# Causal softmax attention: scores of two heads at once on row halves of TensorE, masks on GpSimd and VectorE

### Which function is being tuned?

```python
def _L0_attn_b_ref(x, Wq, bq, Wk, bk, Wv, bv, Wo, bo):
    N_Q, N_KV = (16, 4)
    B, T, C = x.shape                       # 4, 1024, 256
    g, d = N_Q // N_KV, C // N_Q            # 4, 16
    q = _rope((x @ Wq + bq).reshape(B, T, N_Q, d).transpose(0, 2, 1, 3))
    k = _rope((x @ Wk + bk).reshape(B, T, N_KV, d).transpose(0, 2, 1, 3))
    v = (x @ Wv + bv).reshape(B, T, N_KV, d).transpose(0, 2, 1, 3)
    qg = q.reshape(B, N_KV, g, T, d)
    scores = jnp.einsum('bhgnd,bhsd->bhns', qg, k) / sqrt(d)   # summed over g
    mask = jnp.tril(jnp.ones((T, T), dtype=bool))
    att = jax.nn.softmax(jnp.where(mask, scores, -jnp.inf), axis=-1)
    y = jnp.einsum('bhns,bhsd->bhnd', att, v)
    return y.transpose(0, 2, 1, 3).reshape(B, T, C // g) @ Wo + bo
```

### What does the change do?

Keys of two heads are placed together, head h on row half h, as the queries already are, so there are four key placements instead of eight. The scores of two heads are then two matmuls of 64 rows each, one on the upper and one on the lower row half, into two banks, in `max_pair` and `exp_pair`. The mask matmuls are gone: the maxima of diagonal pieces are taken by VectorE in one instruction that adds a mask from SBUF and takes the maximum, and GpSimd sets the masked exponentials to zero after ScalarE has written them. The schedule is rewritten in steps of pairs, and in "Z" the wait for the maxima stands behind the placement.

```diff
-MAX_PIECES = [[(h, i, s0, min(s0 + SPAN, (i + 1) * P)) for h in (HP * p, HP * p + 1) for i in range(f * ST, (f + 1) * ST)
-               for s0 in range(0, (i + 1) * P, SPAN)] for f, p in UNITS]
+MAX_PIECES = [[(h, i, s0, min(s0 + SPAN, (i + 1) * P)) for i in range(f * ST, (f + 1) * ST) for s0 in range(0, (i + 1) * P, SPAN)
+               for h in (HP * p, HP * p + 1)] for f, p in UNITS]
 
 PIECES = [(u, h, j, max(j * P, f * SPAN), (f + 1) * SPAN) for u, (f, p) in enumerate(UNITS) for j in range((f + 1) * ST)
           for h in (HP * p, HP * p + 1)]
 NE = len(PIECES)
 FIRST_OF = [min(m for m in range(NE) if PIECES[m][0] == u) for u in range(len(UNITS))]
 LAST_OF = [max(m for m in range(NE) if PIECES[m][0] == u) for u in range(len(UNITS))]
+NPAIRS = NE // HP
 QUAD = 4
 NQUADS = NE // QUAD
-RING, LAG = 3 * QUAD, 5
+RING = 3 * QUAD
...
+SECOND_HIGH_AT = 0
+BIAS_AT, ROOTS_AT = 8, 16
+WEIGHED_AT, COUNTED_AT = 19, 20
...
-    steps[-1] += [("V", 0, 0)] + [("K", 0, h) for h in range(2)] + [("Q", 0, 0)] + [("K", 0, h) for h in range(2, 4)] + maxima[0]
-    steps[-1] += [("Q", 0, 1), ("P", 1, 0), ("Z", 0, 0), ("P", 1, 1)]
-    spread(maxima[1], 0, 4)
-    spread([("K", 1, 0), ("K", 1, 1), ("Q", 1, 0)], 3, 5)
-    steps[5] += [("Z", 0, 1)]
-    spread(maxima[2], 5, 14)
-    steps[8] += [("V", 1, 0)]
-    spread([("K", 1, 2), ("K", 1, 3), ("Q", 1, 1)], 11, 14)
-    steps[14] += [("Z", 1, 0)]
-    spread(maxima[3], 15, 29)
-    steps[30] += [("Z", 1, 1)]
-    steps[24] += [("Y", 0, p) for p in range(HP)]
-    steps[26] += [("U", 0, 0)]
+    steps[-1] += [("V", 0, 0), ("K", 0, 0), ("Q", 0, 0)] + [slot for pair in maxima[0] for slot in pair]
+    steps[-1] += [("K", 0, 1), ("Q", 0, 1), ("P", 1, 0), ("Z", 0, 0), ("P", 1, 1)]
+    spread(maxima[1], 0, 3)
+    steps[3] += [("Z", 0, 1)] + [(kind, 1, p) for p in range(HP) for kind in "KQ"]
+    spread(maxima[2], 4, 8)
+    steps[7] += [("Z", 1, 0), ("V", 1, 0)]
+    spread(maxima[3], 8, 14)
+    steps[14] += [("Z", 1, 1)]
+    steps[12] += [("Y", 0, p) for p in range(HP)]
+    steps[13] += [("U", 0, 0)]
     for i in range(2):
-        steps[28 + 2 * i] += [("O", 0, i)]
+        steps[14 + i] += [("O", 0, i)]
         steps[WEIGHED_AT] += [("W", 0, i)]
-    steps[41] += [("Y", 1, 0)]
-    steps[NE] += [("Y", 1, 1), ("U", 1, 0)] + [("O", 1, i) for i in range(2)] + [("W", 1, i) for i in range(2)]
+    steps[21] += [("Y", 1, 0)]
...
-        self.later = sb("later", [P, P], BF16)
-        self.earlier = sb("earlier", [P, P], BF16)
+        self.later = sb("later", [P, SPAN])
...
-        kT = sb("kT", [P, NKV, S], F32R)
+        kT = sb("kT", [P, HP, S], F32R)
+        max_scrap = sb("max_scrap", [P, 2, SPAN], BF16)
...
-                nc.vector.tensor_reduce(w.part_max[:, h, i, s0 // SPAN:s0 // SPAN + 1], ps_f[SLOT_NO[slot] % NBANKS][:, 0:s1 - s0],
-                                        AX.X, ALU.max).then_inc(ring_dve, 1)
+                dst, src = w.part_max[:, h, i, s0 // SPAN:s0 // SPAN + 1], ps_f[SLOT_NO[slot] % NBANKS][:, 0:s1 - s0]
+                if s1 == (i + 1) * P:
+                    earlier = [slot for slot in DIAGONAL_MAXIMA[:DIAGONAL_MAXIMA.index((u, n))] if slot[1] % HP == n % HP]
+                    if earlier:
+
+                        dve.wait_ge(ring_dve, taken_before(("M", *earlier[-1]), False) + 1)
+                    nc.vector.tensor_tensor_reduce(max_scrap[:, h % HP, 0:s1 - s0], src, w.later[:, SPAN - (s1 - s0):SPAN], 1.0, -3e38,
+                                                   ALU.add, ALU.max, dst).then_inc(ring_dve, 1)
+                else:
+                    nc.vector.tensor_reduce(dst, src, AX.X, ALU.max).then_inc(ring_dve, 1)
...
+            def mask(m):
+
+                pool.wait_ge(exp_done, m + 1)
+                block = probs[:, m % RING, 0:P]
+                nc.gpsimd.affine_select(out=block, in_=block, compare_op=ALU.is_ge, fill=0.0, base=0, pattern=[[1, P]],
+                                        channel_multiplier=-1).then_inc(masked, 1)
+
             w.root(pool, 1)
             router.clear(pool)
             pool.wait_ge(w.weights_in, w.WEIGHTS * 16)
             rotate_second_half()
-            add_bias(0)
-            add_bias(1)
-            for i in range(2):
-                router.root(pool, i)
-                router.weigh(pool, i)
+            for t in range(NPAIRS):
+                if t == BIAS_AT:
+                    add_bias(0)
+                    add_bias(1)
+                if t == ROOTS_AT:
+                    for i in range(2):
+                        router.root(pool, i)
+                        router.weigh(pool, i)
+                for m in range(HP * t, HP * t + HP):
+                    if DIAGONAL[m]:
+                        mask(m)
...
-                    h, i, s0, s1 = MAX_PIECES[u][n]
-                    f, p = UNITS[u]
-                    if n == 0:
-                        pe.wait_ge(ring_act, taken_before(("Q", f, p), True) + 1)
-                    diagonal = s1 == (i + 1) * P
-                    last = nc.tensor.matmul(dst[:, 0:s1 - s0], qT_front[:, p, i * P:(i + 1) * P], kT[:, h, s0:s1],
-                                            start=True, stop=not diagonal)
-                    if diagonal:
-                        last = nc.tensor.matmul(dst[:, s1 - s0 - P:s1 - s0], w.ident_b[:, :], w.later[:, :], start=False, stop=True)
                 if kind == "Z":
+                    place(dst, b, half_rows(a), False)
                     pe.wait_ge(max_step, 2 * (UNITS.index((a, b)) + 1))
-                    place(dst, b, half_rows(a), False)
                     for i in range(ST):
                         last = nc.tensor.matmul(dst[:, i * P:(i + 1) * P], w.minus_max[:, a * ST + i, b, :], w.ident_r[:, :],
                                                 start=False, stop=i == ST - 1)
...
+            def max_pair(u, n):
+
+                _, i, s0, s1 = MAX_PIECES[u][n]
+                f, p = UNITS[u]
+                if n == 0:
+                    pe.wait_ge(ring_act, taken_before(("Q", f, p), True) + 1)
+                banks = [bank_of(("M", u, n + k)) for k in range(HP)]
+                for k, dst in enumerate(banks):
+                    rows = slice(k * PART, (k + 1) * PART)
+                    last = nc.tensor.matmul(dst[:, 0:s1 - s0], qT_front[rows, p, i * P:(i + 1) * P], kT[rows, p, s0:s1], start=True, stop=True)
+                last.then_inc(ring_filled, HP)
...
-            def exp_piece(m):
-                u, h, j, n0, n1 = PIECES[m]
+            def exp_pair(t):
+                first = HP * t
+                u, _, j, n0, n1 = PIECES[first]
                 f, p = UNITS[u]
-                if m == FIRST_OF[u]:
+                if first == FIRST_OF[u]:
                     pe.wait_ge(ring_act, taken_before(("Z", f, p), True) + 1)
-                if m >= SCORE_BANKS:
-                    pe.wait_ge(exp_done, m - SCORE_BANKS + 1)
-                dst = ps_b[m % SCORE_BANKS]
-                diagonal = n0 == j * P
-                last = nc.tensor.matmul(dst[:, 0:n1 - n0], kT[:, h, j * P:(j + 1) * P], qT[:, p, n0:n1], start=True, stop=not diagonal)
-                if diagonal:
-                    last = nc.tensor.matmul(dst[:, 0:P], w.ident_b[:, :], w.earlier[:, :], start=False, stop=True)
-                last.then_inc(scores_ready, 1)
+                if t:
+                    pe.wait_ge(exp_done, first + HP - SCORE_BANKS)
+                for k in range(HP):
+                    rows = slice(k * PART, (k + 1) * PART)
+                    last = nc.tensor.matmul(ps_b[(first + k) % SCORE_BANKS][:, 0:n1 - n0], kT[rows, p, j * P:(j + 1) * P], qT[rows, p, n0:n1],
+                                            start=True, stop=True)
+                last.then_inc(scores_ready, HP)
...
+                if DIAGONAL[first + QUAD - 1]:
+                    pe.wait_ge(masked, sum(DIAGONAL[:first + QUAD]))
...
-                if m >= LAG and m % QUAD == LAG % QUAD:
-                    value_quad(m // QUAD - 1)
+                if 0 <= t < NPAIRS:
+                    exp_pair(t)
+                    if t % 2 and t >= 3:
+                        value_quad(t // 2 - 1)
...
-            sel[k, HP + h, 0, [up + e, up + PART - DA + e]] = 1
-            sel[k, HP + h, 1, up + DA + e] = 1
-        key_ones[up + MAX_ROW:up + MAX_ROW + 2, h % HP] = 1
+            sel[k, HP + h // HP, 0, [up + e, up + PART - DA + e]] = 1
+            sel[k, HP + h // HP, 1, up + DA + e] = 1
+        key_ones[up + MAX_ROW:up + MAX_ROW + 2, 0] = 1
```

More of the change, by code:

```diff
@@ L1508 @@
 LAST_OF = [max(m for m in range(NE) if PIECES[m][0] == u) for u in range(len(UNITS))]
+NPAIRS = NE // HP
 QUAD = 4
 NQUADS = NE // QUAD
-RING, LAG = 3 * QUAD, 5
+RING = 3 * QUAD
 SCORE_BANKS = 3
-SECOND_HIGH_AT = 2
-WEIGHED_AT, COUNTED_AT = 37, 39
+DIAGONAL_MAXIMA = [(u, n) for u, pieces in enumerate(MAX_PIECES) for n, (_, i, _, s1) in enumerate(pieces) if s1 == (i + 1) * P]
+DIAGONAL = [n0 == j * P for _, _, j, n0, _ in PIECES]
+SECOND_HIGH_AT = 0
```

(97 more changed lines are left out.)

2 lines of the change are left out of this document (removed).

### What did one profiled run look like?

One profiled execution on the slowest core, in us unless ns is written; L12 is line 12 of the kernel. 1 busy time (PEld: TensorE's weight loads), 2 busy tenths in 40 slices (PEclk: granted clock), 3 DMA queues, 4 the chain that ended last, 5 costly groups with the idle time before them and its releaser, 6 DMA issues.

```text
span 363.4 us, 6358 instructions; the slowest of 8 cores (362.5 to 363.4 us)
## 1 busy us (share of the span) xinstructions
PE 348.8 (96%) x2150; PEld 259.8 (71%) x2150; DVE 260.4 (72%) x627; ACT 208.1 (57%) x446; POOL 173.9 (48%) x182
## 2 busy tenths in 40 slices
PE   8999999999999999999999999999899899989986
PEld 7877877777778878878777767766765575655655
DVE  3796886687687687686786798887855585763763
ACT  1797776467655475676466576284233546464553
POOL 4368476547756447476547777566110700030520
PEclk9999999999999999999999999999999999999999
DMA  6980101005402001000000000008200000000002
GB/s 168 325 247 9 59 3 48 26 0 149 148 0 74 0 0 60 1 3 0 2 0 0 3 0 2 3 0 247 72 0 0 2 1 2 1 2 0 2 1 58
DMA packets 9381, 15.57 MB, mean 43 GB/s; under 512 B 2563, under 2 KB 6276, under 8 KB 9222
## 3 DMA queue, kind: packets, MB, share of 16 engines
q1 hardware_dynamic: 8806, 14.92, 13.9%
q10 hardware_dynamic: 544, 0.26, 0.2%
HBM read 14.65 MB, written 0.52 MB: 42 GB/s over the span
## 4 chain that ended last, share of the span: by engine, by line
PE 80%; DVE 9%; ACT 4%; issue 3%; POOL 2%; DMA 1%; SPq 0%; DVEq 0%; POOLq 0%; ACTq 0%
PE proj L1004 16%; PE ps_w L1115 12%; PE ps_o L1076 7%; PE ps_s L1055 7%; PE ps_o L1070 7%; PE ps_u L1089 5%; PE ps_y_c L2082 3%; PE ps_f_c L2010 2%; PE ps_b_c L2058 2%; PE ps_f_c L1989 2%; DVE qT L592 1%; DMA x_sb<-in_x 1%; PE ps_f_c L1970 1%; PE ps_f_c L2024 1%; DVE qT L614 1%
## 5 line engine op out<-in xcount | busy, mean ns | idle before, releaser
L920 POOL TENSOR_TENSOR swapped<-swapped,sin_sb 128x512 f32<-128x512 f32 x40 | 53.2, 1334 | 36.4 <-ACT swapped L796 36.3
L944 POOL TENSOR_TENSOR v_dec_lo<-v_dec,v_dec_hi 128x512 fp32r<-128x512 f32 x28 | 36.3, 1296 | 37.4 <-ACT v_dec_hi L831 37.3
L1004 PE MATMUL proj<-xnT_hi,wkq_hi 128*128 128x512 f32 x74 | 43.2, 584 | 0.1
L934 POOL TENSOR_TENSOR q_dec<-qT,outer_sb 128x512 f32<-128x512 f32 x28 | 41.0, 1463 | 4.1 <-DVE qT L592 2.5
L795 ACT ACTIVATE swapped<-proj 64x512 f32<-64x512 f32 x37 | 22.0, 595 | 25.8 <-PE proj L1004 25.7
L820 ACT ACTIVATE v_dec<-v_rows,vdecay_sb 128x128 f32<-128x128 f32 x112 | 35.6, 389 | 0.3
L840 ACT ACTIVATE oT_hi<-ps_o 128x512 fp32r<-128x512 f32 x28 | 16.6, 594 | 32.5 <-PE ps_o L1076 32.5
L592 DVE TENSOR_TENSOR qT<-qT,swapped 128x512 f32<-128x512 f32 x32 | 32.9, 1048 | 1.5 <-POOL swapped L920 1.5
L1055 PE MATMUL ps_s<-qT,kT 128*128 128x512 f32 x64 | 33.3, 602 | 0.7 <-DVE qT L592 0.5
L1779 DVE TENSOR_REDUCE part_max_c<-ps_f_c 128x1 f32<-128x512 f32 (+3 forms) x48 | 23.9, 550 | 13.1 <-PE ps_f_c L2010 8.2
L634 DVE TENSOR_TENSOR oT_lo<-ps_o,oT_hi 128x512 fp32r<-128x512 f32 x28 | 19.3, 689 | 18.9 <-ACT oT_hi L840 18.9
(11 more groups left out here) (334 smaller groups left out, 877.9 us busy)
## 6 DMA issues: line engine op xcount, KB each, us to landing
raw_wo<-in_wo SPq DMA_DIRECT2D x4, 512.0 KB, 4.2
w<-in_w SPq DMA_DIRECT2D x2, 1024.0 KB
raw_kq<-in_wkq SPq DMA_DIRECT2D x3, 640.0 KB, 4.6
x_sb<-in_x SPq DMA_DIRECT2D x4, 256.0 KB, 5.5
rope_c<-in_a_rope SPq DMA_DIRECT2D x1, 1024.0 KB, 7.9
decay_sb<-in_decay SPq DMA_DIRECT2D x1, 768.0 KB, 10.2
outer_sb<-in_outer SPq DMA_DIRECT2D x1, 768.0 KB, 11.2
sel_in_c<-in_a_sel SPq DMA_DIRECT2D x1, 768.0 KB, 6.7
```

What stands on the lines that cost most here:

```text
L920: nc.gpsimd.tensor_tensor(swapped[:, r % NSWAP, :], swapped[:, r % NSWAP, :], sin[:, f * HALF:(f + 1) * HALF], ALU.mult)\
L934: nc.gpsimd.tensor_tensor(q_dec[:, s % 2, :, :], qT[:, f, :, i * P:(i + 1) * P], outer[:, g * GROUP:(g + 1) * GROUP, :], ALU.mult).then_in ...
L944: nc.gpsimd.tensor_tensor(v_dec_lo[:, n % 2, :], v_dec[:, n % 2, :], v_dec_hi[:, n % 2, :].bitcast(F32), ALU.subtract)\
L1004: last = nc.tensor.matmul(dst, lhs(k, a), rhs(k, b), start=i == 0, stop=i == len(PRODUCTS) - 1)
```

### What were the times without the change?

| What | Value |
|---|---|
| median of 3 runs | 366.1 us |
| the profiled execution, its time | 365.33 us |
| the profiled execution, span of the slowest core | 363.4 us |
| spans of the eight cores | 362.5 to 363.4 us |
| TensorE busy | 348.8 us (96%) |
| VectorE busy | 260.4 us (72%) |
| ScalarE busy | 208.1 us (57%) |
| GpSimd busy | 173.9 us (48%) |
| chain of work that ended last, share of TensorE | 80% |
| granted TensorE clock, mean | 0.996 to 1.000 |

### What happened to the run time?

Change in run time: +4.1%.

The kernel with the change takes 381.2 us (median; 380.4 to 381.9) against 365.8 us before: a ratio of 1.041, interval 1.039 to 1.044. I had forecast 358 us; the kernel is 15 us slower than the one before and 23 us above the forecast. In some executions of any of these kernels one die has a lower clock than the other and the time is longer; the medians, ratios and mean clocks of this text leave them out.

The account below looks back on a forecast made before the run. TensorE bounds the attention before the change, VectorE after it. The last shift 6 us earlier and some 2 us behind it gave 366.1 - 8 = 358 us, with a range of 353 to 363 us.

Parts of the forecast that it names:

- the forecast gain of 8 us: Whole kernel: about 6 us from an earlier last query shift plus some 2 us behind it, 366.1 to 358 us.
- TensorE is the bound where the change acts: Attention, 290 to 300 us, before the change: TensorE busy 9.97 of 10 us, VectorE 7.61, ScalarE 4.41.
- A pair costs 0.39 us: Score pairs on row halves: matmuls overlap, two weight loads of 0.195 us do not; at most 15.2 us saved on TensorE.
- The masked maximum costs 0.07 us more: Diagonal maxima on VectorE: 16 averaging 0.48 us, plus an estimated 0.07 us each for the masked form.
- GpSimd's selects cost nothing: Masking of exponentials: GpSimd's 32 selects run beside the other work, where GpSimd is nearly idle.
- The way to a slower kernel that I named: Masked maximum at half speed adds 15 us on VectorE, giving 373 us; chance of any slower result 0.10.
- VectorE becomes the bound: Second half's attention: from 287 us, maxima of 19.8 us plus some 5 us put the last query shift near 312.5 us.
- the 6 us: Last shift of the queries: forecast near 312.5 us instead of 318.75 us, 6 us earlier.
- Behind it 2 us more are gained: After the last shift: pairs without mask matmuls give some 2 us, until ScalarE holds them at 0.600 us an exponential.
- after the attention nothing changes: Rest of the kernel behind the attention: no gain or loss forecast.
- Sum: 366.1 - 8 = 358 us: Whole kernel: 8 us off 366.1 us gives 358 us, range 353 to 363 us; chance of faster 0.84.

### Why was the prediction wrong?

The main cause of the 15 us is TensorE's clock. With the scores in pairs and the masks gone TensorE stands idle between waits for VectorE and ScalarE, from 290 to 300 us for 2.5 of 10 us; its granted clock, 0.996 to 1.000 on every core before, falls to 0.93 to 0.97 as a mean of the whole span, because in stretches of the attention it is 0.50; and the projections and placements that end the waits run at that half clock. The proof is a kernel with the change and 41 useless wide matmuls, some 33 of them in places where TensorE had stood idle: clock 0.992 or more on every core, 367.6 us instead of 381.2 us. Issuing every score pair twice, also useless, gave 374.1 us. A second, smaller part is not the clock: on cores at full clock, with those matmuls in, the forecast gain of 8 us did not come either.

Point by point:

- *TensorE is the bound where the change acts, busy 9.97 of 10 us.* Right for the kernel before, and it was the warning I did not read: TensorE, that full, kept a clock of 1.00, and idle for a quarter of the same stretch it did not.
- *A pair costs 0.39 us, since the two weight loads do not overlap.* The size was about right (0.34 us behind another pair, 0.42 to 0.44 us next to a matmul over all rows), the reason was not. In the timeline of the changed kernel (core 0, full clock) the two 64-row loads take 0.19 us together. More than a pair behind a pair costs is paid where a matmul over all rows and a pair follow one another. The Trainium skill, page "TensorEngine Tiling (Array Packing)", section "Key Properties", says both: different tiles can load and multiply in parallel, and a change of tiling mode drains the engine; the common load of 0.19 us and the steps of 0.42 and 0.44 us against 0.34 us agree.
- *The masked maximum costs 0.07 us more; GpSimd's selects cost nothing.* Nearly right: a masked maximum follows the last after 0.62 us, a plain one after 0.60 us, so it costs even less; a select takes 0.292 us, and no wait of TensorE in the attention ended on one (core 0). The way to a slower kernel that I named, a masked maximum at half speed with 373 us, did not occur; with the masks as matmuls again the kernel took 380.9 us, no less.
- *VectorE becomes the bound: keys and queries of the second half arrive near 287 us, 32 maxima follow, and the last shift of the queries comes near 312.5 instead of 318.75 us.* This is the step that failed. On core 0 the shift came at 323.2 us, on the two slowest cores at 327.5 us. The keys and queries of the second half were all in place at 293.1 us only, 6 us later than near 287 us. VectorE could not start: it took the first maxima of the third unit at 294.2 us, later than the 289.2 us of before, after standing idle for 6.3 us. In that time TensorE did eight matmuls of placements at 0.43 us each, with half clock, where it needs 0.23 us, all of them ahead of the first score. Then VectorE was the bound for 9 us, as forecast, which left TensorE idle once more and cost its clock a third time. The clock is not all of it. With the 41 useless matmuls, on a core with full clock, VectorE took those first maxima at 292.0 us, and the last shift came at 318.3 us, against 318.6 us in the same view of the kernel before: none of the 6 us were gained. The new order puts all four placements of the second half's keys and queries behind the shift of the second unit and ahead of the first score; before, three of six stood ahead of that shift and the other three came later, among the maxima. How much of the missing 6 us is this order, and how much the added matmuls, no run separates. (The forecast's own terms add up to 287 + 24.8 = 311.8 us, not 312.5 us, which changes nothing.)
- *Behind it 2 us more are gained, and after the attention nothing changes.* From the last shift to the last pair of scores it took 13.7 us on that core (323.2 to 336.8 us) and 13.0 us before: nothing was gained.
- *Sum: 366.1 - 8 = 358 us.* Every term was taken at full clock; the loss of clock, 13.6 us at least, was put at nothing without a reason. The cores' spans against their clocks, drawn on to 1.000, give 358 us for a core (361 us by a flatter line that the kernels with added matmuls suggest) and 363 us before, a gain of 2 to 5 us; this stays an estimate, since no run had full clock without added matmuls. What is shown is that with the clock back and 41 added matmuls the kernel is 0.6% slower than the one before (0.4 to 0.8%); its cores with a clock of 0.999 or more took 363.2 to 365.0 us. With eight more of them it took 370.2 us, 2.6 us more, on another chip. Whether a kernel in this order can keep its clock without added matmuls and then be faster stays open. Moving the second keys and queries in between the maxima, a change of order alone, did not do it: 382.8 us at a clock of 0.938.

### What carries over to other kernels?

When a change takes work from a TensorE that is busy nearly all of the time (96% here), look first at what it will wait for in the space it gains: if the waits are spread over the stage, price everything behind each of them at half clock too, and give that outcome a chance of its own. Read the granted clock by stretch and by core, not the mean alone, and draw span against clock over the cores; it gives an estimate of how much of a loss is clock. Then look whether the forecast gain is there on a core that kept its clock. If a loss is clock, useless matmuls in the waits, into a bank that is about to be overwritten and with no wait moved for their sake, are the test, and nearly the remedy.

### What else the runs showed of the hardware

- Two matmuls on the two row halves do run at the same time: 0.34 us from one pair of 512 columns to the next, where two matmuls over all 128 rows, at 0.23 us each, take 0.46 us. From such a matmul to a pair it is 0.44 us and from the pair to such a matmul 0.42 us, so a useless matmul between two pairs added 0.52 us (0.44 + 0.42 - 0.34), more than twice its 0.23 us.
- Busy is not enough to bring the clock back. With a useless matmul over all rows ahead of every pair the clock stayed at 0.50 from 308 to 336 us while TensorE was busy 4.00 of every 4 us; its work there was pairs, useless matmuls, value matmuls of 32 columns and others mixed. In the changed kernel without them (core 0) it came back within 8 us twice, behind placements and projections over all rows, and after some 13 us the third time, behind mixed work. What kind of work counts, and how much, these runs do not settle.
- One wait of 1.24 us in otherwise full work did not cost the clock: in the kernel before TensorE was busy for 0.76 of the 2 us from 284 to 286 us and kept 1.00. With the change it was busy for 0.86 and 0.87 us in two such stretches in a row and fell to 0.50.
- The moment of a fall differs by core: in one execution of the changed kernel, eight cores with the same program had mean clocks from 0.937 to 0.965 and spans from 368.7 to 378.7 us, where those of the kernel before lay within 0.9 us. The time is that of the slowest core.
